# Sharing loads between two DMA queues and reordering the head loop of a transformer layer

### What does this kernel compute?

```python
Q, K, V = proj(Wq, bq), proj(Wk, bk), proj(Wv, bv)
Q = _apply_rope(Q, cos, sin); K = _apply_rope(K, cos, sin)
scores = einsum('bhqd,bhkd->bhqk', Q, K) / sqrt(128)
att = einsum('bhqk,bhkd->bhqd', softmax(where(causal, scores, -inf)), V)
x = layernorm(x + einsum('bsd,ed->bse', att, Wo) + bo)
# absmean_quant(w) = sign(w) * (|w| >= 0.7 * mean(|w|))
h = gelu(einsum('bsd,fd->bsf', x, absmean_quant(w1)) + b1)
x = layernorm(x + einsum('bsf,df->bsd', h, absmean_quant(w2)) + b2)
```

### What was edited?

Three edits. The loads of odd weight tiles for the absolute sums are issued by ScalarE's queue instead of SyncE's. In the last stage the loads of odd `hs` tiles are issued by ScalarE's queue too. In the head loop, attention is done for head h-1 instead of h-2, after the rotation of head h instead of ahead of it, and the loads of the next head's weights and V are issued at the end of the iteration.

```diff
-            DMA("sync", abuf[par][:, 0:tc], iap, buf("abuf%d" % par).take(), d_ab[par])
+            DMA("sync" if par % 2 == 0 else "scalar", abuf[par][:, 0:tc], iap,
+                buf("abuf%d" % par).take(), d_ab[par])
...
-    def emit_prefetch_wqk(hn):
+    def emit_prefetch(hn):
         if hn >= H:
             return
         DMA("gpsimd", wq_s[:], wqTr[:, :, hn * 128:(hn + 1) * 128],
             buf("wq_s").take(), d_wq)
         DMA("gpsimd", wk_s[:], wkTr[:, :, hn * 128:(hn + 1) * 128],
             buf("wk_s").take(), d_wk)
-
-    def emit_prefetch_vh(hn):
-        if hn >= H or hn < 1:
-            return
         hpn = hn % 2
         DMA("sync", vh_s[hpn][:], v_dr[:, :, hn * 128:(hn + 1) * 128],
             list(VDONE) + buf("vh_s%d" % hpn).take(), d_vh[hpn])
 
     for h in range(H):
         emit_proj(h)
-        if h >= 2:
-            emit_attn(h - 2)
-        if h >= 2:
-            emit_prefetch_vh(h - 1)
-        emit_prefetch_wqk(h + 1)
         emit_rope(h)
+        if h >= 1:
+            emit_attn(h - 1)
         emit_stats(h)
-    emit_prefetch_vh(H - 1)
-    emit_attn(H - 2)
+        emit_prefetch(h + 1)
     emit_attn(H - 1)
...
-                DMA("sync", hs[hi_][:], h_d[fc, :, sbi * 512:(sbi + 1) * 512],
+                DMA("sync" if hi_ % 2 == 0 else "scalar",
+                    hs[hi_][:], h_d[fc, :, sbi * 512:(sbi + 1) * 512],
```

### What did one profiled run look like?

How to read it: one execution, slowest core, us unless ns; L and a number is a source line. 1 busy time by engine, 2 the same in 40 slices (tenths; PEclk the granted TensorE clock), 3 DMA queues, 4 the chain that set the end, 5 groups by cost and what they waited for, 6 DMA issues and landing times.

```text
span 6063.6 us, 50041 instructions; the slowest of 8 cores (6009.4 to 6063.6 us)
## 1 busy us (share of the span) xinstructions
PE 3717.8 (61%) x14288; PEld 1361.5 (22%) x14288; DVE 2384.0 (39%) x3426; ACT 1199.2 (20%) x2076; POOL 163.1 (3%) x193
## 2 busy tenths in 40 slices
PE   1765544445444444554545549999968768688552
PEld 0222111111111111110111114444423323233220
DVE  3003455655555555557233335454530000000323
ACT  0112233333333333333122211111110000000000
POOL 1000000000000000000101100000000000000000
PEclk9988766666666676666777779999989989899786
DMA  5344633333333333100767758888964454544544
GB/s 90 84 96 115 148 84 84 84 84 84 84 84 83 84 84 77 29 22 17 108 110 115 111 126 226 230 226 229 229 216 146 131 171 135 173 133 138 147 143 149
DMA packets 744520, 743.20 MB, mean 123 GB/s; under 512 B 270777, under 2 KB 598458, under 8 KB 731966
## 3 DMA queue, kind: packets, MB, share of 16 engines
q1 hardware_dynamic: 465502, 504.04, 30.6%
q0 software_dynamic: 214240, 101.73, 13.1%
q10 hardware_dynamic: 64512, 134.25, 6.8%
HBM read 638.14 MB, written 134.22 MB: 127 GB/s over the span
## 4 chain that ended last, share of the span: by engine, by line
PE 40%; DMA 28%; DVE 15%; issue 8%; ACT 6%; another core or an unknown queue 2%; ACTq 1%; DVEq 0%; SPq 0%; POOL 0%; POOLq 0%
PE pH L205 15%; DMA hs<-h_d 9%; PE pY L205 9%; PE pA L205 7%; PE pS L205 5%; DMA abuf<-w2T 4%; DMA wo_s<-woT 4%; DMA abuf<-w1T 3%; DVE dsum L683 3%; ACT expb L654 3%; PE pV L205 2%; DMA outT<-outt 2%; DMA x_d<-x1f 2%; DMA qsw<-kf 2%
## 5 line engine op out<-in xcount | busy, mean ns | idle before, releaser
L205 PE MATMUL pY<-hs,w2r 128*128 128x512 bf16 x4096 | 991.8, 393 | 429.0 <-DMA hs<-h_d 324.1
L205 PE MATMUL pH<-x1bf,w1q 128*128 128x512 bf16 x4096 | 887.1, 380 | 60.7 <-DVE w1q L998 60.7
L205 PE MATMUL pV<-expb,vh_s 128*128 128x512 bf16 x640 | 313.1, 489 | 530.6 <-DVE expb L664 355.6
L205 PEld LDWEIGHTS pY<-hs,w2r 128*128 128x128 bf16 x4096 | 381.2, 100 | 1039.5 <-issue 707.0
L205 PEld LDWEIGHTS pH<-x1bf,w1q 128*128 128x128 bf16 x4096 | 401.4, 98 | 547.5 <-issue 66.2
L1197 DVE TENSOR_TENSOR z2t<-z2t,x1r 128x512 f32<-128x512 f32 x64 | 44.3, 692 | 908.2 <-ACT z2t L1193 658.8
L683 DVE TENSOR_TENSOR dsum<-dsum,expb 128x512 f32<-128x512 f32 x512 | 349.6, 687 | 77.9 <-ACT expb L654 64.7
L205 PE MATMUL pA<-att_s,wo_s 128*128 128x512 bf16 x1024 | 286.6, 444 | 137.1 <-DMA wo_s<-woT 137.1
L205 PE MATMUL pS<-wv_s,x_bf 128*128 128x512 bf16 x1024 | 240.7, 390 | 152.6 <-DMA wv_s<-wvT 152.6
L419 DVE TENSOR_TENSOR absac<-absac,absred 128x1 f32<-128x1 f32 x256 | 40.9, 160 | 741.4 <-ACT absscr L412 738.7
L1030 DVE SCALAR_TENSOR_TENSOR w2qs<-w2b,t_t,a2b 128x2048 bf16<-128x2048 f32 x64 | 150.5, 2352 | 387.8 <-DMA w2q_d<-w2qs 385.5
(11 more groups left out here) (165 smaller groups left out, 3274.1 us busy)
## 6 DMA issues: line engine op xcount, KB each, us to landing
hs<-h_d SPq DMA_DIRECT2D x1024, 128.0 KB, 2.6
abuf<-w1T SPq DMA_DIRECT2D x256, 256.0 KB, 4.0
abuf<-w2T SPq DMA_DIRECT2D x256, 256.0 KB, 4.7
w1b<-w1T SPq DMA_DIRECT2D x64, 1024.0 KB, 14.5
w2b<-w2T SPq DMA_DIRECT2D x64, 1024.0 KB, 9.5
wo_s<-woT POOLq DMA_DIRECT2D x64, 512.0 KB, 8.5
h_d<-hb ACTq DMA_DIRECT2D x64, 512.0 KB, 8.1
w2q_d<-w2qs ACTq DMA_DIRECT2D x64, 512.0 KB, 10.0
```

The source lines that it names most:

```text
L205: e.matmul(o, l, r, start=a, stop=b, skip_group_check=True)),
```

### How fast was the old version?

| What | Value |
|---|---|
| Time, median of 2 runs | 6061.94 us (6053.96 to 6069.91) |
| Profiled execution, its own time | 6065.12 us |
| Its span on the slowest core | 6063.6 us |
| Spans of the 8 cores | 6009.4 to 6063.6 us |
| Mean granted TensorE clock of the cores | 0.796 to 0.802 |
| Busy: TensorE matmul / VectorE / ScalarE | 61% / 39% / 20% |
| Chain that ended last | TensorE 40%, DMA 28%, VectorE 15%, ScalarE 6% |

### Did it help?

The kernel now needs 4.2% more time.

The changed kernel took 1.042 times as long as the kernel before, with a 95% interval of 1.0386 to 1.0451: it is slower by 4.2%, which at 6062 us before is +254 us. The medians are 6424.16 us (13 runs) and 6124.81 us (10 runs); in some executions the chip granted one half of the cores a lower clock, which lengthens both kernels, and where it lengthened one by more than about 1%, the ratios and times compared from here on leave it out or are read on a core outside that half. The profiled execution of the changed kernel took 6329.11 us, its slowest core spanned 6327.6 us, and its cores had a granted clock of 0.787 to 0.792, where the cores of before had 0.796 to 0.802.

The account below looks back on a forecast made before the run. The prediction took two stages, the head projection and the last stage, as bound by waiting for loads, not by TensorE. It summed 6062 + 480 - 20, rounded down to 6450 us, range 6200 to 6690 us.

Parts of the forecast that it names:

- An odd load stops ScalarE until it lands, and TensorE with it: Head projection: ScalarE stands still for each odd tile's landing, twice per eviction; TensorE, with two banks, waits along.
- A block would take 9.9 us: Head projection, one eviction to the next: 0.67 + 2 x (3.8 + 0.63 + 0.19) = 9.9 us, 4.9 more than before.
- 3.8 us for a landing: Odd weight tiles' loads: estimated 3.8 us each with fewer in flight, against 4.7 us with up to four.
- A block took 5.0 us before: Head projection of the kernel before: eight evictions on ScalarE, one every 5.0 us, from 1909.35 to 1944.43.
- +480 us: Head loop: seven lengthened blocks in each of the 14 heads that still have tiles cost 480 us in all.
- The new order would give about 0: Head loop: rotation ahead of attention lengthens the mask wait by what it takes off the statistics' wait, about 0.
- The swap of rotation and attention: Head loop: moves waiting from the statistics (21 us per head) to the mask (18.66 us before), net about 0.
- The last stage would change by -20 us: Last stage: less steady waiting for activation tiles, minus odd tiles held behind evictions between sweeps, net -20 us.
- 100 us of gain by a second queue: Last stage: two issuing queues may take 100 us off TensorE's 256.0 us of waits for activation tiles.
- 80 us of loss between sweeps: Last stage: odd tiles stand behind the evictions between sweeps, some 5 us in 16 sweeps, 80 us.

### Why the outcome lay near the forecast, and which steps were wrong

The change made the kernel 4.2% slower (ratio 1.0419, interval 1.0386 to 1.0451), +254 us. The main cause is the loads of the odd weight tiles, put on ScalarE's queue directly ahead of the sums that use them. With this edit alone the kernel lost 4.4% (+269 us); with the same loads on the same queue, issued four tiles earlier, it took 6055 and 6085 us against 6062 to 6072 us of the kernel before. The forecast, 6450 us with a range of 6200 to 6690 us, named this cause, and its number was in part luck. It gave 211 us too much to the weight tiles (480 against 269), missed 102 us of gain from the new order, and missed 149 us of loss in the last stage (-20 against +129); the first two errors put it too high, the third too low. Its terms added up to 6522 us, and 72 us were rounded away, where the ratio puts the changed kernel at 6316 us.

- **An odd load stops ScalarE until it lands, and TensorE with it: right.** ScalarE's waits for these tiles between 500 and 2900 us rose from 257 to 678 us with the edit alone, and went back to 271 us with the loads issued ahead. The Trainium skill, in "DMA: Bandwidth & Descriptors", Rules for kernel authors, asks to issue a load early and to wait for it late; the two kernels, some 260 us apart by the place of the load alone, agree.
- **A block would take 9.9 us: too long.** A block is 16 matmuls and their eviction by ScalarE, with the sums of two odd tiles before the next eviction. The forecast took 3.8 us for a landing, an estimate without a row behind it, and added a sum's 0.63 + 0.19 us to each of the two landings. The landing was 3.1 us (median), and the eviction and the first sum ran beside a landing: the next load goes to another buffer, and was issued 0.04 us after the sum began. What is left is two landings and one sum, 2 x 3.1 + 0.63 = 6.8 us; measured were 49.3 / 7 = 7.0 us.
- **A block took 5.0 us before: misread.** The seventh eviction was taken for the eighth; it was 6.0 us in that head and 5.4 us on average. Together the two made +480 us of what was +164 us in the changed kernel, and +263 us with the edit alone. The V stage, where 64 tiles are summed too, was left out of the forecast; it lost 9 us.
- **The new order would give about 0: wrong.** Alone it made the kernel faster, ratio 0.9831, -102 us. The swap of rotation and attention is worth nothing, as forecast: TensorE's wait in the statistics fell from 342 to 53 us, its wait for the mask rose from 353 to 627 us, and a head without tiles took 132.3 us before and 133.1 us after. What the forecast passed over is the third part of that edit, the later issue of the next head's query and key weights. These two loads took about 10 us each to land and were issued during the projection, where they shared the time with the tiles of the sums; issued later, they leave ScalarE's waits for tiles at 121 us instead of 257. With them alone put back into the projection the changed kernel went from 1.0419 to 1.0575, +95 us. A load that nobody waits for was costing time through those that somebody waits for.
- **The last stage would change by -20 us: wrong in sign.** The forecast set 100 us of gain by a second queue against 80 us of loss between sweeps. The loss between two sweeps was right: 5 us estimated, 5.0 us measured over eleven of them. The gain did not come: with the first odd loads of a sweep moved ahead of the evictions, eleven sweeps took 909.6 us against 899.0 us before, and TensorE waited 293.8 us for activation tiles against 274.0 us. A second loss was not seen: the square root of the last norm, which ScalarE had taken 59 us ahead of its use, came to stand behind the odd loads. The three intervals with the norm in them lost 9.1 us each instead of 5.0; of these 12 us more in all, the trace shows 8 as TensorE's wait for what is made from the root, and the rest is open. Alone this edit cost 2.1% (+129 us); its last stage was 89 us longer in the profile, and the difference between the two is open as well. The Trainium skill, in "Trainium Kernel Development and Optimization", Key Constraints, says that loads from several queues run on the same 16 DMA engines and that several issuers save issue time only. One issue took 0.33 us here, and a step of a sweep about 1.2 us, so there was little of it to save; the traces agree.

The parts add up nearly: +269 - 102 + 129 = +296 us against +254 us for all three, each with an interval of 20 to 42 us to either side. The profile says the same by stages: the head loop +261 us with the weight tiles' edit alone, +168 us with the new order beside it, and the last stage +86 us.

### What carries over to other kernels?

In these traces a load on ScalarE's queue stood in ScalarE's stream like any other instruction: 32 such loads held it for 68 us. Before moving one there, look at what stands directly behind it (its consumer: the whole landing is exposed) and at what it waits for (a buffer that another engine frees: all later work of the engine waits too, even work that used to run ahead). If it must go there, issue it where its buffer comes free, tiles ahead of its use, and test that against leaving it where it was. When a loop is reordered, follow each background load to the stretch in which it now runs: moving the next head's weight loads (two of 512 KB) out of the stretch that waits for loads was the one gain in this change, about 100 us.

### What did the runs show that had not been expected?

- Two issuing queues brought nothing measurable here even when no load was exposed: 6055 and 6085 us against 6062 to 6072 us with the weight tiles, and 909.6 us against 899.0 us over eleven sweeps with the activation tiles (one execution each).
- Loads landed sooner while the kernel ran slower: 3.1 us against 4.7 us (median of the odd w2 tiles). With the loads issued four tiles ahead they took 4.6 us again and the kernel was back at its old time. That fewer are in flight at once when each is waited for is the likely reason, not shown by itself. A short landing is no sign of a well-fed stage; the idle time ahead of the consumer is (678 us against 257 us with the edit alone).
